# Start-up of a one-core transformer-block kernel: order of weight loads, blank products, column blocks of the fused weight

## The edit

Six things change together. (1) The blank products grow from 7 to 10. (2) The coefficients and scales of the updates, which had a small DMA of their own, become four more columns in the rows of the first update. (3) The SyncE queue no longer waits for the key/value weight before it asks for Wf; the constants come before Wf; one of the four gathers of the second tile's mixing matrices moves from GpSimd's queue to SyncE's. (4) W with B2 is fetched, rounded and split in two blocks of columns (the first 256, which the fused products 0 and 1 read, and the other 384) over all rows, where it was by rows before. (5) The orders on TensorE, VectorE, ScalarE and GpSimd in the start-up are changed to match, and Wo, which takes the place of W with B2, is asked for on SyncE's queue. (6) In the last round but one of the main loop (k == PAIRS - 2) the transpose of the gated values comes after the values and the expert products after the scores. The diff, cut to its core:

```diff
-BLANK_PRODUCTS = 7
+BLANK_PRODUCTS = 10
+EARLY = 2 * P
...
+        def w2b2_part(early, half):
+            return slice(2 * half, 2 * half + 2), slice(0, EARLY) if early else slice(EARLY, D + E2 * R2)
+
+        def first_condition(engine, b):
+            at = SEQ_PER_TILE + b
+            which = engine.value_load(cond_sb[0:1, at:at + 1], min_val=0, max_val=15)
+            engine.dma_start(wbd[S * b:S * b + S, 1, S * b:S * b + S],
+                             wcond[bass.ds(which, 1)].rearrange("a c d -> (a c) d")).then_inc(w_first[b // 3], 16)
...  # SyncE's queue
-            sp.dma_start(cw[:, 0:2, :], cs).then_inc(sm["cw_in"], 16)
...
-            sp.wait_ge(wkv_in, 16)
+            first_condition(sp, SEQ_PER_TILE - 1)
+            sp.dma_start(const[:, :], consts).then_inc(sm["const_in"], 16)
             sp.dma_start(wfull[:, :, :], wf).then_inc(sm["wf_in"], 16)
-            sp.dma_start(const[:, :], consts).then_inc(sm["const_in"], 16)
-            sp.dma_start(w2b2_raw[:, 0:2, :], w2b2[:, 0:2, :]).then_inc(sm["w2_in"], 16)
-            sp.dma_start(w2b2_raw[:, 2:4, :], w2b2[:, 2:4, :]).then_inc(sm["w2_rest"], 16)
+            sp.dma_start(w2b2_raw[:, :, 0:EARLY], w2b2[:, :, 0:EARLY]).then_inc(sm["w2_in"], 16)
+            sp.dma_start(w2b2_raw[:, :, EARLY:], w2b2[:, :, EARLY:]).then_inc(sm["w2_rest"], 16)
...
             v_to_dram(0, 1)
+            sp.wait_ge(sm["w2b2_l"], 2)
+            sp.wait_ge(sm["w2b2_l_dve"], 2)
+            sp.dma_start(wo_raw, wo).then_inc(sm["wo_in"], 16)
             spread_v(0, 0)
...  # GpSimd
             wq_low(3)
-            w2b2_low(0)
-            w2b2_low(1)
+            w2b2_low(True)
             rope_sum(0, 0)
             k_low(0)
+            rope_sum(0, 1)
             k_blocks_low(0, 0, 0)
-            rope_sum(0, 1)
-            k_blocks_low(0, 0, 1)
             q_low(0, 1)
             rope_sum(0, 2)
+            k_blocks_low(0, 0, 1)
             q_low(0, 2)
+            w2b2_low(False)
+            shift(0, 0)
             k_blocks_low(0, 1, 0)
-            shift(0, 0)
-            k_blocks_low(0, 1, 1)
             shift(0, 1)
             normalise(0, 0)
             normalise(0, 1)
+            k_blocks_low(0, 1, 1)
...  # ScalarE
             wq_high(0)
+            mix_high(0, 1)
             wq_high(1)
             wq_high(2)
-            mix_high(0, 1)
             wq_high(3)
...  # VectorE
             wq_low(0)
+            mix_low(0, 1)
             wq_low(1)
-            mix_low(0, 1)
             full_weight(0)
             full_weight(1)
             full_low(0)
             full_weight(2)
+            rope(0, 0)
             full_low(1)
             full_weight(3)
-            rope(0, 0)
+            rope(0, 1)
             full_low(2)
             full_low(3)
-            rope(0, 1)
-            w2b2_low(2)
-            w2b2_low(3)
+            w2b2_low(True)
             rope(0, 2)
             mix_low(1, 0)
             add_identity(0)
+            w2b2_low(False)
+            fused_low(0)
             language_biases()
-            fused_low(0)
...
-                dve.wait_ge(sm["cw_in"], 16)
-                nc.vector.tensor_tensor(cw[:, 2, :], cw[:, 0, :], cw[:, 1, :], ALU.mult).then_inc(sm["scaled"], 1)
+                dve.wait_ge(update_in[0], 16)
+                nc.vector.tensor_tensor(weight[:, :], scales[:, 0, :], scales[:, 1, :], ALU.mult).then_inc(sm["scaled"], 1)
...  # TensorE
-            mix(0, 0)
             update_product(0, 1)
             update_product(1, 1)
+            mix(0, 0)
             mix(0, 1)
...
-                if pair(p):
+                if pair(p) and k < PAIRS - 2:
                     transpose_gated(p, 0)
                 values(k, 2)
                 values(k, 3)
+                if k == PAIRS - 2:
+                    transpose_gated(p, 0)
-
-                if pair(p):
+                if pair(p) and k < PAIRS - 2:
                     add_experts(p, 0)
                 scores(n, 0)
+                if k == PAIRS - 2:
+                    add_experts(p, 0)
```

More of the change, by code:

```diff
@@ L21 @@
 NUMBERS = HALF + P
+SCALES = 4
+HALF_UPDATE = 2 * D + SCALES
 LANG_BIAS = 5.0
@@ L40, with program @@
 UNITS = 4
-BLANK_PRODUCTS = 7
+EARLY = 2 * P
+BLANK_PRODUCTS = 10
 UNIT = 2 * HKV * S
-def program(nc, x, xT, cond, lang, wcond, wqkv, wo, w2b2, a2r, wf, afbf, cs, bias, consts, out):
+def program(nc, x, xT, cond, lang, wcond, wqkv, wo, w2b2, a2r, wf, afbf, bias, consts, out):
     x_t = x.rearrange("(n b) c f -> n (b c) f", b=SEQ_PER_TILE)
@@ L79, in program @@
         a2r_sb = sb("a2r_sb", [P, C, ROUT])
[L80 to L83, removed]
+        afbf_sb = sb("afbf_sb", [P, 2 * HALF_UPDATE - SCALES])
+        af_sb = [afbf_sb[:, HALF_UPDATE * e:HALF_UPDATE * e + D] for e in range(2)]
+        bf_sb = [afbf_sb[:, HALF_UPDATE * e + D:HALF_UPDATE * e + 2 * D] for e in range(2)]
+        scales = afbf_sb[:, 2 * D:HALF_UPDATE].rearrange("p (w e) -> p w e", w=2)
+        weight = sb("weight", [P, 2])
         bias_sb = sb("bias_sb", [P, D])
@@ L113, in program @@
         xres = wfull[:, 0:2, :].rearrange("p a (b n) -> p (a b) n", b=2)
-        y = afbf_sb[:, 0:2, :]
-        x1 = afbf_sb[:, 2:4, :].rearrange("p a (b n) -> p (a b) n", b=2)
+        y = afbf_sb[:, 0:2 * D].rearrange("p (t n) -> p t n", t=2)
+        x1 = afbf_sb[:, HALF_UPDATE:HALF_UPDATE + 2 * D].rearrange("p (c n) -> p c n", c=C)
         x1_even = [wfull_hi[:, 2 * a:2 * a + 2, :].rearrange("p a (b n) -> p (a b) n", b=2) for a in range(2)]
@@ L176, in gated_columns @@
             return output_banks(p, t)[0][:, HALF:HALF + P]
-        names = """const_in cond_in cw_in wf_in w2_in wo_in a2r_in bias_in zeroed wkv_h wkv_l wq_h wq_l wq_l_pool wo_h wo_l
+        names = """const_in cond_in wf_in w2_in wo_in a2r_in bias_in zeroed wkv_h wkv_l wq_h wq_l wq_l_pool wo_h wo_l
             scaled wprod wfull_sum wfull_h wfull_l w2b2_h w2b2_l w2b2_l_dve fused_sum fused_h fused_l a2r_h a2r_l
@@ L182, in program @@
             wo_done x1_sum x1_h x1_l fin gate_steps gate_exp gated ghT ghT_h ghT_l fin2 y_sb
-            xres_in ids_in w_first biased x1_l_last w2_rest wo_l_dve"""
+            xres_in ids_in biased x1_l_last w2_rest wo_l_dve"""
         sm = {n: sem(n) for n in names.split()}
         wkv_in = sem("wkv_in")
+        w_first = [sem("w_first_pool"), sem("w_first_sync")]
         wq_in = [sem(f"wq_in{half}") for half in range(2)]
@@ L300, in _ @@
             pool.wait_ge(sm["zeroed"], 2)
[L301 to L305, removed]
+            for b in range(SEQ_PER_TILE - 1):
+                first_condition(pool, b)
             def subtract(dst, full, high, signal):
@@ L366, in router_low, with w2b2_low @@
                 subtract(fw_lo[:, :, 0:ROUT], a2r_sb[:, :, :], fw_hi[:, :, 0:ROUT], sm["a2r_l"])
-            def w2b2_low(c):
-                pool.wait_ge(sm["w2b2_h"], c + 1)
-                subtract(w2b2_lo[:, c, :], w2b2_raw[:, c, :], w2b2_hi[:, c, :], sm["w2b2_l"])
+            def w2b2_low(early):
+                pool.wait_ge(sm["w2b2_h"], 1 if early else 3)
+                rows, cols = w2b2_part(early, 0)
+                subtract(w2b2_lo[:, rows, cols], w2b2_raw[:, rows, cols], w2b2_hi[:, rows, cols], sm["w2b2_l"])
             def body(k):
@@ L432, in _ @@
             normalise(0, 1)
+            k_blocks_low(0, 1, 1)
+            rope_sum(1, 0)
+            k_low(1)
             wo_low(0)
-            rope_sum(1, 0)
             wo_low(1)
-            k_low(1)
             for k in range(PAIRS - 1):
@@ L449, in _ @@
         def _(act):
-            act.dma_start(afbf_sb[:, 0:2, :], afbf[:, 0:2, :]).then_inc(update_in[0], 16)
-            act.dma_start(afbf_sb[:, 2:4, :], afbf[:, 2:4, :]).then_inc(update_in[1], 16)
+            act.dma_start(afbf_sb[:, 0:HALF_UPDATE], afbf[:, 0:HALF_UPDATE]).then_inc(update_in[0], 16)
+            act.dma_start(afbf_sb[:, HALF_UPDATE:HALF_UPDATE + 2 * D],
+                          afbf[:, HALF_UPDATE:HALF_UPDATE + 2 * D]).then_inc(update_in[1], 16)
             act.wait_ge(sm["cond_in"], 16)
@@ L461, in _ @@
                 act.dma_start(wqkv_raw[:, rows, 0:D], wqkv[:, rows, 0:D]).then_inc(wq_in[half], 16)
[L463 to L466, removed]
             def load_rest():
@@ L480, in wq_high, with w2b2_high @@
                 nc.scalar.copy(wqkv_hi[:, c, 0:D], wqkv_raw[:, c, 0:D]).then_inc(sm["wq_h"], 1)
-            def w2b2_high(c):
-                act.wait_ge(sm["w2_in" if c < 2 else "w2_rest"], 16)
-                nc.scalar.copy(w2b2_hi[:, c, :], w2b2_raw[:, c, :]).then_inc(sm["w2b2_h"], 1)
+            def w2b2_high(early, half):
+                act.wait_ge(sm["w2_in" if early else "w2_rest"], 16)
+                rows, cols = w2b2_part(early, half)
+                nc.scalar.copy(w2b2_hi[:, rows, cols], w2b2_raw[:, rows, cols]).then_inc(sm["w2b2_h"], 1)
             def mix_high(n, t):
@@ L645, in _ @@
             full_high(1)
-            w2b2_high(0)
+            value_high(0)
```

(38 more changed lines are left out.)

## The program it belongs to

```python
def reference(x, cond_id, lang_id, Wc, Wq, Wk, Wv, Wo, W, Wr, A2, B2, Wf, bias, A, Bf, coeffs, scales):
    h = einsum('bct,bcd->bdt', x, Wc[cond_id])             # mix
    q, k, v = rope(h @ Wq.T), rope(h @ Wk.T), h @ Wv.T     # 32 query heads, 8 key heads of 16
    a = softmax(q @ k.T / 4 + causal) @ v
    x = x + a @ Wo.T
    logits = x @ Wr.T + 5.0 * one_hot(lang_id)
    gates = softmax over the top 2 of logits
    z = x @ W.T + 2.0 * sum_e gates_e * (x @ A2_e.T) @ B2_e.T
    return x + z @ Wf.T + bias + sum_e coeffs_e * scales_e * (z @ A_e.T) @ Bf_e.T
```

## Where the time went without the edit

| | us |
|---|---|
| time, median of 3 runs (lowest to highest) | 299.38 (299.36 to 299.5) |
| the profiled execution: its own time | 299.54 |
| the profiled execution: its span | 297.5 |
| TensorE (PE) busy in the span | 286.7 (96%) |
| VectorE (DVE) busy | 204.7 (69%) |
| GpSimd (POOL) busy | 185.1 (62%) |
| ScalarE (ACT) busy | 131.7 (44%) |

### Its profile

How to read it: one execution, slowest core, us unless ns; L and a number is a source line. 1 busy time by engine, 2 the same in 40 slices (tenths; PEclk the granted TensorE clock), 3 DMA queues, 4 the chain that set the end, 5 groups by cost and what they waited for, 6 DMA issues and landing times.

```text
span 297.5 us, 6358 instructions
## 1 busy us (share of the span) xinstructions
PE 286.7 (96%) x2266; PEld 270.8 (91%) x2266; DVE 204.7 (69%) x489; ACT 131.7 (44%) x289; POOL 185.1 (62%) x176
## 2 busy tenths in 40 slices
PE   5999799999999999999999999999999998999995
PEld 4589699798989999999999999999999998998994
DVE  1389787665867588676878587757867586748554
ACT  1487362835462426434652446243643464234221
POOL 4078689767794758574875479375857488475010
PEclk9999999999999999999999999999999999999999
DMA  7980541023102240113202320215011200203011
GB/s 218 369 325 1 163 121 44 1 35 112 39 3 32 64 156 5 26 46 115 70 18 55 107 76 2 36 45 172 4 28 44 91 18 19 55 0 108 35 37 71
DMA packets 34433, 22.06 MB, mean 74 GB/s; under 512 B 21602, under 2 KB 28386, under 8 KB 34274
## 3 DMA queue, kind: packets, MB, share of 16 engines
q1 hardware_dynamic: 32002, 17.42, 20.1%
q10 hardware_dynamic: 2272, 4.22, 4.4%
q0 software_dynamic: 128, 0.02, 0.0%
HBM read 16.40 MB, written 5.24 MB: 73 GB/s over the span
## 4 chain that ended last, share of the span: by engine, by line
PE 77%; DVE 9%; POOL 7%; ACT 3%; issue 2%; DMA 2%; DVEq 0%; SPq 0%; POOLq 0%
PE b_qkv L1046 29%; PE b_out L1046 17%; PE b_s L1046 9%; PE b_po L1156 5%; PE b_mix L1059 4%; DVE rope_sin L725 2%; PE b_out L1222 2%; PE b_s L1141 2%; PE b_po L1141 2%; POOL q_sum L328 2%; PE b_out L1230 2%; POOL wqkv_raw L313 2%; DMA cw<-cs_dram 2%; PE b_out L1220 2%; POOL QT_lo L308 1%
## 5 line engine op out<-in xcount | busy, mean ns | idle before, releaser
L313 POOL TENSOR_TENSOR wqkv_raw<-wqkv_raw,rowmax 128x512 f32<-128x512 f32 x32 | 33.6, 1051 | 61.9 <-DVE rowmax L737 61.8
L1046 PE MATMUL b_qkv<-hT_hi,wqkv_hi 128*128 128x256 f32 x192 | 54.2, 282 | 0.0
L1046 PE MATMUL b_qkv<-hT_hi,wqkv_lo 128*128 128x256 f32 x192 | 54.0, 281 | 0.0
L1046 PE MATMUL b_qkv<-hT_lo,wqkv_hi 128*128 128x256 f32 x192 | 54.0, 281 | 0.0
L532 ACT ACTIVATE wqkv_raw<-wqkv_raw 128x512 f32<-128x512 f32 x32 | 20.1, 630 | 57.6 <-POOL wqkv_raw L313 57.6
L318 POOL TENSOR_TENSOR wqkv_raw<-wqkv_raw,rowinv 128x512 f32<-128x512 f32 x32 | 34.1, 1068 | 5.3 <-DVE rowinv L745 5.2
L1046 PEld LDWEIGHTS b_qkv<-hT_hi,wqkv_hi 128*128 128x128 f32 x192 | 36.3, 189 | 0.6 <-DVE hT_lo L699 0.5
L1046 PEld LDWEIGHTS b_qkv<-hT_lo,wqkv_hi 128*128 128x128 f32 x192 | 36.3, 189 | 0.0
L1046 PEld LDWEIGHTS b_qkv<-hT_hi,wqkv_lo 128*128 128x128 f32 x192 | 36.3, 189 | 0.0
L347 POOL TENSOR_TENSOR Kbd_lo<-kT_lo,const 128x512 fp32r<-128x512 f32 x32 | 33.6, 1058 | 0.6
L731 DVE TENSOR_TENSOR wqkv_raw<-b_s,const 128x512 f32<-128x512 f32 x32 | 22.1, 691 | 14.0 <-PE b_s L1046 13.5
(11 more groups left out here) (192 smaller groups left out, 768.9 us busy)
## 6 DMA issues: line engine op xcount, KB each, us to landing
xt<-x_dram SPq DMA_DIRECT2D x16, 256.0 KB, 3.6
wfull<-xT_dram SPq DMA_DIRECT2D x8, 512.0 KB, 3.4
out_dram<-afbf_sb SPq DMA_DIRECT2D x16, 256.0 KB, 2.1
wqkv_raw<-wqkv_dram ACTq DMA_DIRECT2D x3, 512.0 KB, 6.2
w2b_raw<-w2b_dram SPq DMA_DIRECT2D x2, 640.0 KB, 8.2
afbf_sb<-afbf_dram ACTq DMA_DIRECT2D x2, 512.0 KB, 5.2
wfull<-wf_dram SPq DMA_DIRECT2D x1, 1024.0 KB, 6.4
w2b_raw<-wo_dram ACTq DMA_DIRECT2D x1, 1024.0 KB, 5.7
```

The source lines that it names most:

```text
L313: nc.gpsimd.tensor_tensor(att[:, u % 2], att[:, u % 2], m, ALU.subtract).then_inc(sm["shifted"], 1)
L1046: last = nc.tensor.matmul(dst, a, b, start=(first and c == 0 and n == 0), stop=(final and c == len(chunks) - 1 and n == 2))
```

## Forecast, written ahead of the run

The prediction took TensorE, busy for 96% of the span, to bound the kernel. Gains of 1.7, 1.8 and 0.75 us, together 4.2, less 1.5 for the late query weight, gave 2.7 us gained: 296.7 us, range 295.0 to 298.9.

## Timing with the edit

New time over old: 1.0085, so slower.

| | before | after |
|---|---|---|
| time, median (lowest to highest; runs), measured in turn on one chip | 299.44 us (297.91 to 301.49; 8) | 302.47 us (301.21 to 308.0; 8) |
| ratio with 95% interval | 1 | 1.0085 [1.0048, 1.0121] |
| the profiled execution: its own time, its span | 299.54, 297.5 us | 302.36, 300.3 us |
| TensorE busy in the span | 286.7 us (96%) | 285.8 us (95%) |

The changed kernel is slower by 0.85%. TensorE's granted clock falls in some of its executions: at a mean clock of 1.000 it took 301.2 to 301.8 us, at 0.993 to 0.994 it took 302.4 to 303.3, and two at 0.989 (307.5 and 308.0 us) are left out of the ratio. The kernel before falls too: of 62 of its executions that were measured beside the experiments, 31 had a mean clock of 0.991 to 0.994 and a median of 299.4 us, and the other 31, at 0.998 to 1.000, a median of 299.5 us.

A forecast was written before the change was run, and what follows sets the result against it.

The forecast's parts named there:

- 4.2 us of gain: Start-up and last round but one: 1.7 us from the clock, 1.8 and 0.75 us from two waits, together 4.2 us.
- The warm clock saves 1.7 us in the updates.: Start-up: TensorE kept busy reaches full pace before the updates; four instructions save 0.43 us each, 1.7 us.
- The wait of 1.8 us of the first scores for the queries' low part goes.: First scores: more than half of GpSimd's 3.12 us on W's remainder moves behind that chain, gaining 1.8 us.
- 1.5 us are lost as the query weight lands late behind Wf.: Start-up: Wf shares the DMA engines, key/value and query weights land later, TensorE waits for the query weight; 1.5 us off.
- The way to a slower kernel that the forecast named: Start-up: query weight some 4 us late stalls the projections, later chain gains nothing: 300.5 us; slower was given 0.08.
- The wait of 0.75 us for the gated values, in the last round but one, is gained.: Last round but one: products put in between take longer than TensorE's 0.8 us wait for gated values; 0.75 us gained.
- TensorE bounds the kernel: it is busy for 96% of the span, so what the start-up gains or loses is carried to the end.: Whole span: TensorE, busy 96%, sets the time, so start-up gains or losses reach the end; basis for 2.7 us gained.

The follow-up runs named there:

- the first half of the change alone: Kernel before plus ten blank products, scales in update rows, new queue order and engine orders up to the query weight; the rest as before: 301.1 us, 1.0062.

## Afterwards

### Why the time went the other way

The changed kernel took 302.47 us where the kernel before took 299.44. Main cause: the work of the late block of W (its last 384 columns), the language biases and Wo was moved to the first scores and behind them, where VectorE, GpSimd and ScalarE, each in its own order, do it ahead of what TensorE needs next. TensorE then waited 1.85 us for VectorE's masked scores (VectorE reads the scores' bank before TensorE writes it again) and 1.44 us for the second tile's probabilities, where it had waited 0.24 us in all at these places, and the 2.86 us that it was ahead at the first scores turned into 1.75 us behind: these waits are 3.05 us of the 4.61, and a low clock behind the first of them, in the profiled execution, is 1.6 us. The last round but one, also changed, lost 0.84 us more. With Wo in a place of its own, the masks ahead of W's late block and the last round but one put back, everything else of the change kept, the kernel took 298.49 us: 3.6 us less than the changed kernel without its two slowest executions (302.1 us), and 0.3% less than the one before.

The forecast was 296.7 us: 4.2 us of gain less 1.5 us. Point by point:

- *The warm clock saves 1.7 us in the updates.* It did: with twenty blank instructions the first four update instructions took 1.88 us instead of 3.59, and the key and value projections began 1.9 us earlier. The updates were ready by 6.17 us, where the forecast had about 6.5 as the earliest.
- *The wait of 1.8 us of the first scores for the queries' low part goes.* In part: 1.02 us remained. TensorE was 2.1 us ahead at the first fused product, the wait gave 0.8 more, and the scores came 2.86 us earlier.
- *1.5 us are lost as the query weight lands late behind Wf.* TensorE never waited for it in the changed kernel, so the term was 0. It did land later, 9.7 us after the request instead of 6.8, but in time. In the run with the first half of the change alone and W by rows, as before, it landed after 12.0 us, TensorE waited 0.6 us for it, and the first scores came 1.4 us later than before. The way to a slower kernel that the forecast named, a stall for the query weight, is thus not how the changed kernel became slower.
- *The wait of 0.75 us for the gated values, in the last round but one, is gained.* This was wrong: the round took 0.84 us longer. The wait was not alone there; it had hidden a wait of about the same length for the transposed probabilities, and the expert products moved behind the scores had hidden 1.14 us of the queries' low part. With this part alone put back the round took 31.34 us, against 32.11 in the changed kernel and 31.27 before.
- *"TensorE bounds the kernel: it is busy for 96% of the span, so what the start-up gains or loses is carried to the end."* This is the step that failed, and with it the sum. The 96% is an average in which the 230 us of loop outweigh the start. From 30.2 to 36.0 us TensorE of the changed kernel was busy 2.93 of 5.80 us and VectorE 5.64. A lead of TensorE at the first scores is worth nothing there unless the mask behind them comes earlier too, and it began at 34.29 us although the scores had ended at 32.3. The forecast had counted what left the first stretch (more than half of W's remainder) and not where it went.

Three runs show how the losses hang together. With the biases alone moved ahead of W's late block, they took 2.7 us beside GpSimd instead of 1.8, the mask came no earlier, and the kernel took 302.79 us. In an execution of that kernel at a full clock, TensorE was 2.31 us ahead at the first scores, waited 1.94 and 1.45 us at the same two places, and was 0.87 us behind at the second tile's values: the waits alone, without a fall of the clock, use up the lead. With the masks alone put first, the wait for them went, and TensorE waited 1.12 and 1.44 us at the values of the first pair instead: 301.39 us. With Wo alone in its own place, the second wait fell to 0.24 us and the first grew to 2.87: 302.89 us. Only with both removed was TensorE still ahead of the kernel before at the second tile's values, by 1.28 us.

TensorE's clock is a second part of the loss in the profiled execution, and explains the smaller share of the measured difference at most. In that execution its granted clock was 0.61 from 36.0 to 40.4 us, a mean between its two levels, right after the stretch in which it had been idle half of the time, and twelve instructions of the third fused product took 4.35 us instead of 2.75. But executions of the changed kernel without the fall still took 301.2 to 301.8 us, and the clock of the kernel before was down in half of its executions (31 of 62, at 0.991 to 0.994), with a median of 299.4 us against 299.5 in the others. What brings the fall is not shown. With a wait of 2.87 us for the masks it fell in all 5 executions, and with Wo in its own place, the masks first and the last round but one as before in none of 10; but with the masks alone put first, and so no wait for them, it fell in 3 of 10, and with waits of 1.84 to 1.94 us in some executions and not in others.

VectorE's stretching beside GpSimd is seen in the rows: the remainder of W's late block takes 1.62 us when GpSimd's remainder of the queries, begun before it, ends 0.81 us after its start, and 2.59 us when a GpSimd instruction of 1.82 us begins with it, so 0.8 us from the end of that GpSimd instruction either time. The Trainium skill, in "SBUF — State Buffer", section "Who interferes with whom", says that a VectorE instruction with two SBUF inputs contends with a GpSimd instruction that reads SBUF. This trace agrees: both of those have two SBUF inputs, and VectorE's remainder ended 0.8 us behind GpSimd's instruction each time.

### What to carry to other kernels

Read which engine sets the pace from the windows of each stage, not from the whole span: a lead of the bounding engine at one point is only carried on if the engines that feed it next come earlier too. When work is moved out of one stage, price it where it lands: write down what then stands ahead of each short instruction that TensorE waits for, on every in-order engine. A wait that is to be removed may hide others of its length, so look at when the next releasers were done before it is counted as a gain.

### What the hardware showed beyond expectation

- Small instructions of VectorE that read the SBUF lost most beside GpSimd in these traces. A cast of 128 x 16 elements ended with the GpSimd instruction in which it began, however late that was: it took 1.18 us from 32.40 us on, within one that ended at 33.56, 0.74 us in the kernel before (31.22 on, GpSimd's end at 31.93), and 0.35 us (29.02 on, GpSimd's end at 29.34) with the biases computed ahead of W's late block. A comparison of 128 x 128 took 0.29 us with GpSimd idle and 1.08 beside it. Moving that work alone into VectorE's idle time, where GpSimd was busy, gained nothing: 302.79 us.
- The same kernel ran with a full clock in some executions and with a lower mean clock in others: the changed kernel took 301.2 to 301.8 us at 1.000 and 302.4 to 303.3 at 0.993 to 0.994. A lower mean clock did not always mean a longer time: with the biases early, Wo early and the last round but one as before, four executions at 0.994 took 300.4 to 300.5 us and six at 0.998 to 1.000 took 300.5 to 301.2.
- The landing time of a weight hung on what another queue fetched beside it, and on the execution: the second half of the query weight took 6.8 us when the other queue held Wf and W back until the key and value weight was in, 9.7 to 10.1 us in the profiles of seven kernels that fetched Wf and then W by blocks of columns beside it, 11.3 us in an eighth of these, and 12.0 us in the one that fetched W by rows.
